# Placing every on-chip array of a fused recurrent-attention and ternary-FFN kernel at multiples of 64 bytes

## The chip, the cores and the metric

The kernel runs on 1 core of a Trainium2 chip. The metric is the device time of one execution in microseconds (us). The core has a matrix engine (TensorE, PE in the rows; its weight loads are a row of their own, PEld), VectorE (DVE), ScalarE (ACT), GpSimd (POOL), and SyncE (SP), which issues transfers here. Matrix products read both operands from the on-chip memory, 128 partitions with one address range each, and write banks of a separate accumulator memory.

## The reference

The input `x` is 16 sequences of 1,024 tokens with 256 features, in float32. Two branches read the same layer-normed `xn` and are added to `x`:

```python
xn = layernorm(x)
# branch 1: a gated linear recurrence over time
t   = (einsum(xn, W_U) * W_V).sum(-1) + xn @ W_toP        # 256 -> 128
Fg  = sigmoid(xn @ W_F)                                   # 256 -> 128
lam = sigmoid(Fg @ W_lam)                                 # 128 -> 64
s   = scan(s = lam * s + t @ B_mat)                       # along the tokens
h1  = (t + s @ C_mat) @ W_fromP                           # 128 -> 256
# branch 2: an FFN with ternary weights and a low-rank addition
h   = xn @ (tern(w_fc) * s1).T + gate * (xn @ v.T @ fast_b.T @ u.T)   # 256 -> 1024
h2  = (relu(h) ** 2) @ (tern(w_proj) * s2).T              # 1024 -> 256
out = x + h1 + h2
```

## The kernel before

The 16,384 tokens are cut into 32 tiles of 512. Features or hidden units lie on the 128 partitions and the 512 tokens of a tile along the free dimension, so a product's moving operand is a tile of 512 columns, or of 256 where tokens are the stationary side. To keep float32 accuracy at the faster float32r format, most values are split into a high part (`xT_h`, `q_h`, `t_h`, ...) and a low part, the rest (`xT_l`, `q_l`, `t_l`, ...), and each product is made of two or three matmuls.

Per tile `i`, in the order that the TensorE block writes out by hand:

- `hidden(i, k, h)` for h = 0 to 7 (L898, L899): four matmuls with a block of `tern1` stationary and `xT_h` or `xT_l` moving, one with `low_st` stationary and `z_st` moving, 512 columns each;
- behind h = 2, `gate_product` and `uz_product` of the next tile (L833, twelve matmuls of 512 columns, `wf_h`, `wf_l`, `uz_h` or `uz_l` stationary, `xT_h` or `xT_l` moving), then `from_product` (L887, twelve of 256 columns, `t_h` or `t_l` stationary and `wfrom_h` or `wfrom_l` moving);
- from h = 2 on `project(i, h - 2)` (L906), eight matmuls of 256 columns with a 128-token block of `q_h` or `q_l` stationary and `tern2` moving; the last two of a tile come in the next tile's h = 0 and 1;
- behind h = 5 `decay_product` (L867, L868) and behind h = 7 `t_product` (L833, six) and `c_product` (L877, L878) of the next tile.

ScalarE takes the ReLU out of the bank (L491), squares it (L497) and makes five of the eight high parts (L500). VectorE makes the low parts (L675 for `q_l`, L633 for `xT_l`, L664 for the lower half of `s_st`), the layer norm's statistics and normalisation two tiles ahead (L592, L612), the scan (L658), and the output (L681, then L692, which adds `xres` to `y_sb` into `obuf`). GpSimd works out mean and reciprocal deviation on 128x4 arrays (L396 to L411). SyncE loads `xbuf` (L314) and `xres` (L327, L347), stores `obuf`, and turns `xn` by way of device memory (`xblk` out, `xT` back, L333 and L335).

The start (about 50 us) loads the weights, makes them ternary and turns them with TensorE transposes against `ident` (L921 for the signs, L968 for `low_rep`, L847 for the first tiles' `xn`). Waits are semaphores written by hand; they name no address.

All 88 on-chip arrays come from one helper, `sb` (L83). They are placed one behind the other in the order in which L90 to L179 name them, each at the next multiple of 32 bytes of a partition. The first one, `wfc_nat`, starts at byte 16,512, which is 258 x 64. A partition's share of an array follows from its shape: `gate_all`, one float, takes 4 bytes, so `ident` behind it starts at 44,768, 32 bytes past a multiple of 64. Worked out in this way from the shapes:

| arrays, in order | bytes past a multiple of 64 | past a multiple of 256 |
|---|---|---|
| `wfc_nat` to `gate_all` (14) | 0 | 128 or 192 |
| `ident`, `sigmoid_ahead` | 32 | 224 |
| `tern1`, `tern2`, `low_st`, `wt_*`, `wf_*`, `uz_*`, `wlam_hl`, `cc_*`, `wfrom_*` | 0 | 0 |
| `s1` to `gate_s1` (small scales, and `s2_cols` to `s2_row_inv`) | 0; four of them 32 | several |
| `sign1` to `low_rep`, `xbuf`, `xres`, `stats` | 0 | 0 |
| `mean` to `newton` (12 arrays of 128x4) | 32 and 0 in turn | several |
| `xn`, `xblk`, `xT`, `xT_h`, `xT_l`, `fg*`, `decay_*`, `lam`, `s_seq`, `s_st`, `z_st`, `t_*`, `r_buf`, `q_*`, `y_sb`, `obuf` (22) | 32 | 224 |

Of the kernel before, what the change touches and what calls it, by code (L numbers as in the profile page):

```python
# [61 lines left out]
def build(nc, x, W_toP, W_U, W_F, W_V, W_lam, B_mat, C_mat, W_fromP, fast_b, w_fc, w_proj, u, v, gate, out):  # L62
# [18 lines left out]

    with ExitStack() as ctx:
        def sb(name, shape, dt=F32):  # L83
            return ctx.enter_context(nc.sbuf_tensor(name, shape, dt))

        def sem(name):
            return ctx.enter_context(nc.semaphore(name))


        wfc_nat = sb("wfc_nat", [P, H, D])  # L90
        wpj_nat = sb("wpj_nat", [P, KD, HID])
        wtop_nat = sb("wtop_nat", [P, KD, P])
        wu_nat = sb("wu_nat", [P, KD, P * AL])
        wv_all = sb("wv_all", [P, P * AL])
# [949 lines left out]
```

## Time and profile before

| | |
|---|---|
| median of 3 runs | 798.17 us (796.6 to 799.15) |
| profiled execution, its own time | 797.17 us |
| its span, first to last instruction | 795.4 us |
| busy in the span: TensorE, VectorE, ScalarE, GpSimd | 768.5, 620.5, 571.0, 222.0 us |
| mean granted TensorE clock | 0.997 |

The profile records one execution. Its span is 1.8 us shorter than its own time, and its own time is 1.0 us under the median of the three runs. Matmuls are pipelined: one may start before the one ahead of it has ended, so the pace of a stream is read from the differences between starts, and the length of a matmul row is more than its share.

### The profile page before, as it was taken

To read this page: it belongs to the slowest core of one execution; us is meant where nothing else is said; L and a number is where in the kernel's file an instruction comes from. 1 tells how busy PE (TensorE), PEld (TensorE's weight loads), DVE (VectorE), ACT (ScalarE), POOL (GpSimd) and SP (SyncE) were. 2 spreads that over 40 slices of the span, in tenths; PEclk is the share of its full clock that TensorE was granted. 3 is DMA by queue.
4 is the path that set the end of the run, shared out by engine and by line. 5 is a ranking of instruction groups with operands and counts; after the bars stand their busy time and mean duration, and the time that the engine had idled before them with its cause. 6 is when DMAs were issued, how large, how long until landed. Compare 5 with 4: busy or idle time off the path is not lost.

```text
span 795.4 us, 13715 instructions
## 1 busy us (share of the span) xinstructions
PE 768.5 (97%) x4512; PEld 674.5 (85%) x4512; DVE 620.5 (78%) x1134; ACT 571.0 (72%) x968; POOL 222.0 (28%) x721
## 2 busy tenths in 40 slices
PE   2889999999999999999999999999999999999996
PEld 2768888888888888888888888888888888888886
DVE  4778778787877878787877888787888778787764
ACT  3557877777787777787777778777777877777774
POOL 4242132333222233322233332323332132333000
PEclk9999999999999999999999999999999999999999
DMA  9103444334344433434433334443443444333211
GB/s 258 51 26 91 122 133 125 89 109 128 83 133 133 113 97 110 113 100 133 134 103 105 113 106 107 134 119 95 116 122 94 118 133 129 85 110 103 56 52 54
DMA packets 97223, 86.18 MB, mean 108 GB/s; under 512 B 7152, under 2 KB 88832, under 8 KB 97152
## 3 DMA queue, kind: packets, MB, share of 16 engines
q1 hardware_dynamic: 95232, 84.76, 38.8%
q10 hardware_dynamic: 1920, 0.54, 0.4%
q8 instruction: 36, 0.59, 0.3%
q14 instruction: 35, 0.29, 0.1%
HBM read 52.77 MB, written 32.51 MB: 107 GB/s over the span
## 4 chain that ended last, share of the span: by engine, by line
PE 95%; DVE 2%; issue 2%; POOL 1%; ACT 0%; SPq 0%; DVEq 0%; ACTq 0%
PE bank L906 30%; PE bank L898 30%; PE bank L833 17%; PE bank L899 7%; PE bank L887 6%; PE bank L877 1%; PE bank L868 1%; PE bank L878 1%; PE bank L867 1%; PE bank L956 0%; PE bank L847 0%; DVE xn L612 0%; DVE s_row_inv L787 0%; DVE sign L732 0%; DVE stats L592 0%
## 5 line engine op out<-in xcount | busy, mean ns | idle before, releaser
L491 ACT ACTIVATE r_buf<-bank,s 128x512 f32<-128x512 f32 x256 | 175.0, 684 | 149.7 <-PE bank L899 147.5
L906 PE MATMUL bank<-tern,q_h 128*128 128x256 f32 x1024 | 251.9, 281 | 0.9 <-DVE q_l L675 0.9
L906 PE MATMUL bank<-tern,q_l 128*128 128x256 f32 x1024 | 250.6, 279 | 0.0
L675 DVE TENSOR_TENSOR q_l<-q_buf,q_h 128x512 fp32r<-128x512 f32 x256 | 173.9, 689 | 52.1 <-ACT q_h L500 45.7
L898 PE MATMUL bank<-xT_h,tern 128*128 128x512 f32 x512 | 202.0, 395 | 0.4 <-ACT low_st L543 0.4
L906 PEld LDWEIGHTS bank<-tern,q_h 128*128 128x128 f32 x1024 | 192.7, 188 | 11.4 <-DVE q_l L675 1.1
L898 PE MATMUL bank<-xT_l,tern 128*128 128x512 f32 x512 | 202.1, 395 | 0.0
L906 PEld LDWEIGHTS bank<-tern,q_l 128*128 128x128 f32 x1024 | 192.2, 188 | 9.9
L497 ACT ACTIVATE q_buf<-r_buf 128x512 f32<-128x512 f32 x256 | 162.2, 633 | 8.2
L396 POOL TENSOR_TENSOR mean<-stats 128x4 f32<-128x4 f32 x32 | 6.9, 217 | 395.7 <-DVE stats L592 389.4
L898 PEld LDWEIGHTS bank<-xT_h,tern 128*128 128x128 f32 x512 | 96.2, 188 | 14.1 <-ACT low_st L543 0.8
L898 PEld LDWEIGHTS bank<-xT_l,tern 128*128 128x128 f32 x512 | 96.0, 187 | 12.6
L899 PE MATMUL bank<-z_st,low_st 128*128 128x512 f32 x256 | 101.1, 395 | 0.0
L500 ACT ACTIVATE q_h<-r_buf 128x512 fp32r<-128x512 f32 x160 | 98.6, 616 | 0.0
L612 DVE TENSOR_SCALAR xn<-xbuf,mean,rstd 128x256 f32<-128x256 f32 x128 | 44.3, 409 | 53.7 <-POOL rstd L411 53.7
L633 DVE TENSOR_TENSOR xT_l<-xT,xT_h 128x512 fp32r<-128x512 f32 x60 | 38.8, 687 | 41.1 <-ACT xT_h L461 41.1
L408 POOL TENSOR_TENSOR newton<-rstd 128x4 f32<-128x4 f32 x96 | 45.2, 471 | 81.9 <-DVE rstd L597 76.9
L899 PEld LDWEIGHTS bank<-z_st,low_st 128*128 128x128 f32 x256 | 48.1, 188 | 11.1
L592 DVE BATCH_NORM_STATS2 stats<-xbuf 128x6 f32<-128x256 f32 x128 | 44.7, 412 | 7.8 <-DMA xbuf<-L_attn_x 7.8
L673 DVE CAST q_h<-q_buf 128x512 fp32r<-128x512 f32 x96 | 40.4, 421 | 4.3 <-ACT q_buf L497 3.3
L681 DVE TENSOR_TENSOR y_sb<-bank,s_row 128x512 f32<-128x512 f32 x64 | 40.9, 681 | 1.3 <-PE bank L906 1.3
L409 POOL TENSOR_TENSOR newton<-newton,var_half 128x4 f32<-128x4 f32 x96 | 39.8, 414 | 7.5
(140 smaller groups left out, 1208.3 us busy)
## 6 DMA issues: line engine op xcount, KB each, us to landing
xbuf<-L_attn_x SPq DMA_DIRECT2D x128, 128.0 KB, 3.9
xres<-L_attn_x SPq DMA_DIRECT2D x32, 512.0 KB, 4.5
out<-obuf SPq DMA_DIRECT2D x31, 512.0 KB, 3.2
turned<-xblk SPq DMA_DIRECT2D x120, 128.0 KB, 2.5
xT<-turned SPq DMA_DIRECT2D x30, 512.0 KB, 4.2
wfc_nat<-L_ffn_w_fc SPq DMA_DIRECT2D x1, 1024.0 KB, 9.8
wpj_nat<-L_ffn_w_proj SPq DMA_DIRECT2D x1, 1024.0 KB, 10.0
wu_nat<-L_attn_W_U SPq DMA_DIRECT2D x1, 512.0 KB, 6.6
```

The source lines that it names most:

```text
L408: link(tt(newton[:, :], rstd[:, :], rstd[:, :], ALU.mult))
L491: act.activation(r_buf[:, h % 2, :], p_bank[h % 2][:, :], ACT.Relu, scale=s1[:, h:h + 1]).then_inc(r_done, 1)
L497: act.activation(q_buf[:, h % QR, :], r_buf[:, h % 2, :], ACT.Square).then_inc(q_done, 1)
L500: act.activation(q_h[:, h % QR, :], r_buf[:, h % 2, :], ACT.Square).then_inc(qh_act_done, 1)
L592: dve.bn_stats(stats[:, c, :], xbuf[:, k % 2, c, :]).then_inc(bn_done, 1)
L612: dve.tensor_scalar(to, row, mean[:, c:c + 1], rstd[:, c:c + 1], ALU.subtract, ALU.mult).then_inc(xn_done, 1)
L675: dve.tensor_tensor(q_l[:, h % QR, :], q_buf[:, h % QR, :], q_h[:, h % QR, :], ALU.subtract).then_inc(ql_done, 1)
L833: ins = pe.matmul(dst, w, m, start=start and n == 0, stop=stop and n == 3 * len(parts) - 1)
L887: pe.matmul(dst, t[:, toks], w[:, :], start=(c % 2 == 0 and n == 0), stop=False, skip_group_check=True)
L898: pe.matmul(dst, tern1[:, kd, cols], m[:, k % 2, kd, :], start=(kd == 0 and m is xT_h), stop=False)
L899: pe.matmul(dst, low_st[:, cols], z_st[:, k % 2, :], start=False, stop=True).then_inc(p_ready, 1)
L906: ins = pe.matmul(dst, m[:, h % QR, c * P:(c + 1) * P], tern2[:, h, :], start=False, stop=(h == H - 1 and m is q_l), skip_group_check=True)
```

## The change

Every array made by `sb` is asked for at a multiple of 64 bytes instead of the default of 32.

```diff
     with ExitStack() as ctx:
         def sb(name, shape, dt=F32):
-            return ctx.enter_context(nc.sbuf_tensor(name, shape, dt))
+            return ctx.enter_context(nc.sbuf_tensor(name, shape, dt, align_bytes=64))
```

The order of the arrays stays. By the same arithmetic as above, the first 14 arrays stay where they are and the other 74 move up: `ident` by 32 bytes, `tern1` to `wfrom_l` by 64, `sign1` to `stats` (with `xbuf` and `xres`) by 320, `xn` and all behind it by 736. All 88 then start at a multiple of 64. Past a multiple of 256, `tern1` to `wfrom_l` and `sign1` to `stats` go from 0 to 64 bytes, and `xn` to `obuf` from 224 to 192. The banks of the accumulator memory are made by another call and stay.

## Rows read from the trace of the kernel before

**Rows 1.** The page, part 1: busy time, share of the span, instructions
```profile
PE 768.5 (97%) x4512; PEld 674.5 (85%) x4512; DVE 620.5 (78%) x1134; ACT 571.0 (72%) x968; POOL 222.0 (28%) x721
```

**Rows 2.** Chain that ended last, in order of time: start us, us, what
```profile
50.83 2.80 PE bank L833 x12
...
750.83 2.80 PE bank L833 x12
```

**Rows 3.** Waits of PE, 60 to 795.4 us: us, times, longest
```profile
PE bank L906 <- DVE q_l L675: 0.9, 1, 0.9
```

**Rows 4.** Timeline of PE inside a tile: start us, us, what
```profile
404.87 0.28 PE L906 MATMUL bank<-tern,q_h 128*128 128x256 f32 x1
...
405.80 0.40 PE L898 MATMUL bank<-xT_h,tern 128*128 128x512 f32 x1
406.96 0.28 PE L906 MATMUL bank<-tern,q_h 128*128 128x256 f32 x1
```

**Rows 5.** Timeline of PE in the start
```profile
22.41 0.63 PE L833 MATMUL bank<-xT_h,wf_l 128*128 128x512 f32 x1
22.84 0.63 PE L833 MATMUL bank<-xT_h,wf_h 128*128 128x512 f32 x1
```

**Rows 6.** Groups by line and shape: busy us, mean ns, idle before
```profile
L906 PEld LDWEIGHTS bank<-tern,q_h 128*128 128x128 f32 x1024 | 192.7, 188 | 11.4 <-DVE q_l L675 1.1
L898 PEld LDWEIGHTS bank<-xT_l,tern 128*128 128x128 f32 x512 | 96.0, 187 | 12.6
L675 DVE TENSOR_TENSOR q_l<-q_buf,q_h 128x512 fp32r<-128x512 f32 x256 | 173.9, 689 | 52.1 <-ACT q_h L500 45.7
L692 DVE TENSOR_TENSOR obuf<-y_sb,xres 128x512 f32<-128x512 f32 x64 | 41.1, 681 | 0.0
L700 DVE TENSOR_TENSOR wu_nat<-wu_nat,wv_all 128x512 f32<-128x512 f32 x2 | 1.3, 688 | 0.0
L451 ACT ACTIVATE t_h<-bank 128x512 fp32r<-128x512 f32 x32 | 19.2, 599 | 28.7 <-PE bank L878 28.6
L540 ACT ACTIVATE tern<-bank 128x512 fp32r<-128x512 f32 x4 | 2.3, 597 | 0.5 <-PE bank L921 0.5
L399 POOL TENSOR_TENSOR mean<-mean,c_half 128x4 f32<-128x4 f32 x32 | 6.4, 200 | 2.5
L402 POOL TENSOR_TENSOR m_dif<-m_dif,c_quarter 128x4 f32<-128x4 f32 x32 | 6.4, 199 | 2.5
```

**Rows 7.** One tile's stretch: busy time of each engine, clock, DMA
```profile
400.66:424.00 23.34, 23.34 (x140) 20.54 (x139) 18.79 (x35) 17.34 (x30) 6.89 (x22) 1.00 0.41 114
```

**Rows 8.** Timeline of DVE and PEld ahead of the c product
```profile
416.76 0.68 DVE L664 TENSOR_TENSOR s_st<-s_seq,s_st 64x512 fp32r<-64x512 f32 x1
...
417.93 0.19 PEld L877 LDWEIGHTS bank<-s_st,cc_h 128*128 128x128 f32 x1
```

**Rows 9.** DMA issues (KB each, median us to landing), and DVE's wait for one
```profile
xres<-L_attn_x SPq DMA_DIRECT2D x32, 512.0 KB, 4.5
xT<-turned SPq DMA_DIRECT2D x30, 512.0 KB, 4.2
DVE stats L592 <- DMA xbuf<-L_attn_x: 7.8, 1, 7.8
```

**Rows 10.** Timeline of the first us: tile 0's x loads and statistics
```profile
0.74 1.82 SPq L314 DMA_DIRECT2D xbuf<-L_attn_x  x4
...
7.76 1.41 DVE L592 BATCH_NORM_STATS2 stats<-xbuf 128x6 f32<-128x256 f32 x4 [7.76 <-DMA xbuf<-L_attn_x]
```

**Rows 11.** The start: pieces of its chain, and its last stretch (as rows 7)
```profile
10.79 0.20 POOL mean L399
...
44.00:48.00 4.00, 3.25 (x16) 2.50 (x16) 3.90 (x10) 2.39 (x4) 0.00 (x0) 0.71 0.00 0
```

**Rows 12.** Single lines of transposes: duration ns min/median/max, first and last start
```profile
L847 PE MATMUL bank<-ident,xn x16: 273/376/474, 17.8 to 48.2; 128*128 128x128 f32 x16
...
L968 PE MATMUL bank<-ident,low_rep x8: 272/272/273, 33.3 to 34.1; 128*128 128x128 f32 x8
```

## The prediction

> **What bounds the kernel now.** Four views tell it, read in this order. The page's busy shares come first: TensorE is busy for 768.5 of 795.4 us, VectorE for 620.5, ScalarE for 571.0 [rows 1]. A busy TensorE may still be waiting inside, so next comes the chain that ended last, in order of time. There the reader is to look at one recurring piece, the twelve matmuls of L833 (the gate and uz products of the next tile). They start at 50.83 us, once a tile from there, and for the last time at 750.83 [rows 2]: 30 steps in 700.00 us, so 23.333 us a tile. Third, the waits from 60 us on: TensorE has a single one, 0.9 us [rows 3]. So from tile 0 to tile 30 the time is the matmul stream, and nothing else. Tiles 0 to 31 at that pace make 746.7 of the 795.4 us; 48.7 us are start and end.
>
> Fourth, the timeline inside a tile. A tile has 62 matmuls of 512 columns (12 in the gate and uz products, 6 in the t product, 2 each in the decay and c products, 40 in `hidden`) and 76 of 256 (12 from `from_product`, 64 from `project`): 31,744 + 19,456 = 51,200 columns in 23,333 ns, 0.4557 ns a column. Both kinds keep that pace: the eight matmuls of 256 columns from 404.87 to 405.80 take 0.93 us, 116 ns each, and the five of 512 from 405.80 to 406.96 take 1.16 us, 232 ns each [rows 4]. This matters below, since the two kinds stand differently in memory. The granted clock there is 1.00, 2.4 GHz [rows 7].
>
> **The change, part by part.** By the shapes, 34 of the 88 arrays start at an odd multiple of 32 bytes: twelve small ones, and `xn` and every array behind it, `xT_h`, `xT_l`, `z_st`, `t_h`, `q_h`, `q_l` and `obuf` among them. After the change none does. The first 14 stay where they are, the others move up by 32 to 736 bytes. No instruction is added, removed or reordered, no wait changes, no transfer changes its size. So the price is the change of each instruction's duration, which I take from pairs of rows that already stand on either side.
>
> *Moving operands.* In `hidden` and all L833 products the moving operand (`xT_h`, `xT_l`) is off the 64 and the stationary one (`tern1`, `wf_h`) is on it; in `project` and `from_product` it is the reverse: moving `tern2`, `wfrom_h` on, stationary `q_h`, `t_h` off. The pace per column is the same [rows 4]: 116 × 2 = 232. A cost of moving operands off the 64 would make the 512-column matmuls dearer per column. I take 0. Bounds: the rows that stand apart for this shape are in the start, where 512 columns take 0.43 us [rows 5]. That is the pace of 1.2 GHz, the lower of the clock's two levels, with nothing on top: 512 / 1.2 = 427 ns. At 2.4 GHz the same would be 213, and 233 is 20 ns above. If all 20 ns (10 for 256 columns) came from whichever operand is off, the change would give back 62 × 20 + 76 × 10 = 2,000 ns a tile, 64 us in 32 tiles. That is the lower end. The upper end is in the second rival.
>
> *Weight loads.* Stationary on the 64 (`tern1`): 187 ns; off it (`q_h`): 188 [rows 6]. 0.
>
> *VectorE, ScalarE, GpSimd.* Subtractions of 128x512 with all arrays off: 689 ns; with all on: 688. ScalarE's copy out of a bank takes 599 ns into an array off the 64 and 597 into one on it. GpSimd's 128x4 products: 200 ns with both operands off, 199 with both on [rows 6]. One kind of row shows a difference: L692, which reads `y_sb` (off) and `xres` (on), takes 681 against 688 or 689 for two operands of one kind. After the change it has two of one kind: 64 × 8 ns = 0.5 us on VectorE, of which a tile bears 16 ns. The cover: VectorE is busy for 18.8 of a tile's 23.3 us, ScalarE for 17.3 [rows 7]. One of the tightest hand-overs of a steady tile is `s_st`: VectorE's last write begins at 416.76 and lasts 0.68, TensorE loads the weights of the c product at 417.93 [rows 8], 0.49 us later. With that cover gone, each further ns a tile would cost 32 ns. 0, with 0 to 0.5 us as bounds.
>
> *Transfers.* These could lose. `xbuf` and `xres`, which start at a multiple of 256 bytes now, come to lie 64 bytes behind one; `xblk`, `xT` and `obuf` go from 224 to 192 bytes behind one. The x loads are issued two tiles ahead; VectorE waited for one only once, for tile 0's, 7.8 us [rows 9]. These loads are issued from 0.74 us on and the first statistics start at 7.76 [rows 10], so about 7.0 us of the start hang on them. The nearest two rows are loads of 512 KB from a boundary (`xres`, 4.5 us to landing) and from 224 bytes behind one (`xT`, 4.2) [rows 9]: off the boundary isn't dearer, though the pieces differ too. I take 0: in the tiles two tiles' time covers it, and in the start the 0.3 of 4.5 us bound it at 7% of 7.0, 0.5 us either way.
> The Trainium skill ("DMA: Bandwidth & Descriptors", How a descriptor splits into AXI transactions) speaks against the change here: a transaction must start at a multiple of 256 bytes, and a descriptor that doesn't fetches unused bytes first. An estimate from its table: 1,024 bytes of an x load take 32 beats from a boundary and 34 from 64 behind it, while 1,024 bytes of a store go from 39 to 38. Those 6% of the 7.0 us would make the sum 797.6 us, and the rows make it 797.2. The two rows above don't bear the rule out, and no others here test it.
>
> *The start.* Its chain goes through GpSimd's small products from 10.79 us on [rows 11], whose arrays all move; 199 against 200 ns gives 0. TensorE's clock falls in the start, to a mean of 0.71 between 44 and 48 us [rows 11], after VectorE's long operations left it idle. A small shift can move this fall. The 0.29 missing over 4 us are 1.2 us of work, which bounds it either way. I take 0.
>
> **The sum.** 0 + 0 + 0 + 0 + 0 leaves the profiled execution at its own 797.17 us (span 795.4, and 1.8 around it). That is 1.0 us below the median of the three runs, 798.17, whose ends are 796.6 and 799.15. The forecast is for such a median: 798.2 us. About 0.3%, 2.4 us, is what a measurement of this kernel can tell from no change.
>
> **The rivals.**
>
> *The stream gets faster* (734 us). The 20 ns above 213 would be the price of an operand off the 64, moving or stationary, and vanish. 798.2 − 64 = 734; the tile would take 21.3 us, still above VectorE's 18.8, so TensorE would still set the pace. For it: every matmul of the steady tiles has just one operand off. Against it: the two kinds have different operands off, of different lengths in relation to the columns (128 columns of weights beside 256 or 512), and yet the same pace to within 1 ns. 3 in 100.
>
> *The two reads clash* (some 805 us, slower). Today the two operands of each steady matmul stand on opposite halves of 64 bytes; afterwards both are on the same. If the stream and the weight load beside it then meet, each matmul pays. The only price for two operands on the same half is VectorE's 688 against 681, 1.1%: of 746.7 us that is 8 us. It decides from 2.4 us / 4,416 matmuls = 0.54 ns a matmul on. Against it: at the full clock TensorE's transposes with `ident` and `xn` (both off) take 273 ns, with `ident` and `low_rep` (opposite) 272 [rows 12]; that is a shorter shape at half the column rate, so it doesn't exclude it. 4 in 100.
>
> *The start shifts* by more than 2.4 us: the fall of the clock goes, or a second comes, and the first loads come earlier or later. 795 or 801 us. For it: the three runs differ by 2.5 us already. Against it: the fall alone is worth 1.2 us and the loads 0.5. 3 in 100 for either sign, and 1 each for the scatter of the runs alone.
>
> *The change has no effect on placement* (the request is ignored): the time of no change, in the forecast.
>
> **How the numbers follow.** Forecast, no change within 0.3%: 84 in 100. Faster: 3 for the stream, 3 + 1 for the start and the scatter, 1 for a small gain that I see no row for, 8 in 100. Slower: 4 + 3 + 1 = 8 in 100. The range is 795.6 to 801.0: down from the forecast by the 1.2 us of the clock, the 0.5 of the loads and some 0.9 of scatter, up by the same and the 0.5 of VectorE's L692, and rounded. The two rivals of the stream, 7 in 100 together, stay outside.
>
> **What would show it.** Right: the twelve L833 matmuls again 23.33 us apart, 116 and 232 ns in the tile, weight loads of 188, no wait of TensorE after 60 us but that at the end, L692 at 688 instead of 681. Wrong: a step other than 23.33, which is the stream (rivals one and two, by its sign); a step of 23.33 with another first L833 start than about 50.8, which is the start; a new wait of TensorE for VectorE, which is the cover of 0.49 us gone.

## The result, and the profile after

| | before | after |
|---|---|---|
| median of 20 runs | 797.21 us (795.76 to 799.41) | 799.82 us (797.55 to 801.72) |
| ratio of times, after to before | | 1.003, 95% interval 1.0018 to 1.0041 |
| profiled execution, its own time and span | 797.17, 795.4 us | 801.49, 799.7 us |
| mean granted TensorE clock | 0.997 | 0.991 |

The changed kernel is 0.3% slower, 2.6 us in the medians. The time lies in the predicted range; the slowdown lies right at the bound called no change, and clear of zero.

The page of the changed kernel: busy time by engine, and the granted clock in 40 slices of 20 us. TensorE is busy for 2.9 us more than in [rows 1], in the same 4,512 matmuls, and the third slice has a lower clock.

```profile
PE 771.4 (96%) x4512; PEld 679.8 (85%) x4512; DVE 621.0 (78%) x1134; ACT 571.3 (71%) x968; POOL 221.8 (28%) x721
...
PEclk9979999999999999999999999999999999999999
```

The chain that ended last, in order of time (start, length, what). The first line is tile 0's normalisation.

```profile
16.71 1.39 DVE xn L612 x4
...
53.42 2.79 PE bank L833 x12
76.80 2.80 PE bank L833 x12
...
755.01 2.80 PE bank L833 x12
```

Thirty tiles take 755.01 − 53.42 = 701.59 us, 23.386 us a tile against 23.333 in [rows 2]. That is 0.053 us a tile, 1.6 us of the 4.3 us between the two spans. The other 2.6 us are older than tile 1: the first line with L833 starts at 53.42 instead of 50.83.

Between the two, TensorE waits for nobody. Its waits from 60 us to the end, in the changed kernel, are the one of [rows 3]:

```profile
PE bank L906 <- DVE q_l L675: 0.9, 1, 0.9
```

So the 0.053 us are in the pace of the matmuls themselves. The timeline of TensorE inside a tile shows where: eight narrow matmuls (256 columns; the wide ones have 512) from 408.26 to 409.21 take 0.95 us, 119 ns each, where [rows 4] had 0.93.

```profile
408.26 0.28 PE L906 MATMUL bank<-tern,q_h 128*128 128x256 f32 x1
...
409.21 0.39 PE L898 MATMUL bank<-xT_h,tern 128*128 128x512 f32 x1
```

Ten ns on one row are the rounding of the view. So I took the difference of successive starts for each of the 138 matmuls of a tile, and its mean over 30 steady tiles (ns for one matmul; a tile's step repeats to within 15 ns after the change and 2 ns before):

```
                       before   after   count   change of a tile
hidden (wide)          232.40   231.25    40      -46 ns
gate, uz (wide)        233.40   232.92    12       -6
t (wide)               232.64   229.87     6      -17
decay, c (wide)        233.53   235.00     4       +6
project (narrow)       117.15   118.72    64     +100
from_product (narrow)  117.43   118.64    12      +15
step of a tile         23,333   23,386            +53
```

The wide matmuls became cheaper (all but the four of decay and c), the narrow ones dearer, and the difference is left over. (The six parts, each rounded, sum to 52.)

The groups of lines of the changed kernel that answer to [rows 6]: busy us, mean ns, idle before.

```profile
L906 PEld LDWEIGHTS bank<-tern,q_h 128*128 128x128 f32 x1024 | 192.8, 188 | 10.6 <-DVE q_l L675 1.1
L675 DVE TENSOR_TENSOR q_l<-q_buf,q_h 128x512 fp32r<-128x512 f32 x256 | 173.9, 689 | 56.5 <-ACT q_h L500 53.2
L898 PEld LDWEIGHTS bank<-xT_l,tern 128*128 128x128 f32 x512 | 96.7, 189 | 12.6
L692 DVE TENSOR_TENSOR obuf<-y_sb,xres 128x512 f32<-128x512 f32 x64 | 41.2, 683 | 0.0
```

Weight loads and VectorE stay: 188 and 188, 187 and 189, 689 and 689, 681 and 683 ns.

The start, in windows of 4 us (busy time and count of TensorE, weight loads, VectorE, ScalarE, GpSimd; granted clock; DMA share, GB/s):

```profile
44.00:48.00 4.00, 3.61 (x14) 2.66 (x14) 3.90 (x8) 2.14 (x4) 0.06 (x1) 0.50 0.00 0
48.00:52.00 4.00, 3.83 (x13) 3.43 (x14) 3.34 (x8) 1.44 (x3) 1.40 (x9) 0.50 0.45 131
```

The clock is at its lower level, 0.50, through both; in [rows 11] it was 0.71 in the first. It fell at about 42 us and rose at about 52; in the kernel before it fell at about 43 and rose at about 46. The second window in the kernel before, where it was back at 1.00:

```profile
48.00:52.00 4.00, 4.00 (x21) 3.24 (x20) 2.98 (x9) 3.36 (x6) 2.00 (x11) 1.00 0.41 131
```

TensorE began 21 matmuls there, and 13 after the change. This is most of the 2.6 us; 0.3 of them are there by the first normalisation already (16.71 against 16.39). Whether it belongs to the change is a question for the experiments.

### The profile page after: what moved, and what is told of

Read it like the earlier page. It is cut to its first block, busy times and chain, and to the rows that moved or that the text cites. A ratio compares the mean times of both kernels' runs of the same rounds, so it can differ in the third digit from the quotient of the medians.

```text
span 799.7 us, 13715 instructions
## 1 busy us (share of the span) xinstructions
PE 771.4 (96%) x4512; PEld 679.8 (85%) x4512; DVE 621.0 (78%) x1134; ACT 571.3 (71%) x968; POOL 221.8 (28%) x721
## 4 chain that ended last, share of the span: by engine, by line
PE 94%; issue 2%; DVE 2%; POOL 1%; ACT 0%; SPq 0%; DVEq 0%; ACTq 0%
PE bank L906 30%; PE bank L898 30%; PE bank L833 17%; PE bank L899 7%; PE bank L887 6%; PE bank L877 1%; PE bank L867 1%; PE bank L868 1%; PE bank L878 1%; PE bank L847 0%; PE bank L956 0%; DVE xn L612 0%; DVE s_row_inv L787 0%; DVE sign L732 0%; DVE stats L592 0%
## 5 line engine op out<-in xcount | busy, mean ns | idle before, releaser
L906 PE MATMUL bank<-tern,q_h 128*128 128x256 f32 x1024 | 254.5, 281 | 0.9 <-DVE q_l L675 0.9
L906 PE MATMUL bank<-tern,q_l 128*128 128x256 f32 x1024 | 254.4, 282 | 0.0
```

Of the source, the lines that this page charges most:

```text
L906: ins = pe.matmul(dst, m[:, h % QR, c * P:(c + 1) * P], tern2[:, h, :], start=False, stop=(h == H - 1 and m is q_l), skip_group_check=True)
```

## The experiments

Three questions: which of the moved arrays carries the 0.21% of the stream (1.7 us in 32 tiles), why, and whether the start belongs to the change. The theories of the pace were, at first: two reads on the same half of 64 bytes clash (the second rival; A in the expectations below), one operand's own place has a price (B), the 0.05 us a tile are chance of one execution (C), or another engine's accesses get in the way. Theory D, the distance between the two operands, came with dist. In the first three kernels the change is cut into its parts by filler arrays that only move what follows.

**x64: the x loads alone.** `xbuf` and `xres` go 64 bytes past the boundary, as in the change; `stats` and all behind it stay.

```diff
+        sb("pad_a", [P, 16])
         xbuf = ...; xres = ...
+        sb("pad_b", [P, 48])
         stats = ...
```

> Only xbuf and xres move, from a multiple of 256 bytes to 64 bytes behind one; every matmul operand keeps its place to a multiple of 256. Theory A (a matmul's pace depends on whether its two operands stand on the same half of 64 bytes) and theory B (it depends on the place of one operand alone): a tile step of 23.333 us as before. Theory of the loads (the loss is in the start, by dearer x loads): landing of xbuf 4.2 us instead of 3.9 and of xres 4.8 instead of 4.5, first statistics 0.2 us later, gate product of tile 0 up to 0.8 us later. Time 797.5 to 798.0 if the loads cost 0.3 to 0.8 us and the stream the rest of the 2.6 us; about 799.8 if the loads are the whole of it; 797.2 if they cost nothing.

Median 797.83 us against 798.33; ratio 0.9992 (0.9976 to 1.0009). No price that can be measured. The granted clock of its profiled execution was 0.85, so only its transfers and first microseconds are read: its loads of `xbuf` land after 4.2 us, as in the changed kernel, against 3.9 to 4.1 in the eight profiled kernels with `xbuf` on the boundary.

**act0 and w32: both operands on one half.** In act0 a filler of 32 bytes ahead of `xn` moves `xn` to `obuf` from 224 to 0 past a multiple of 256; the weights stay at 0. In w32 the weights move to 32 and `xn` to `obuf` stay at 224.

```diff
 # act0
+        sb("pad_a", [P, 8])
         xn = sb("xn", [P, CH * D])
 # w32
+        sb("pad_a", [P, 8])
         tern1 = sb("tern1", [P, KD, HID], F32R)
 ...
+        sb("pad_b", [P, 56])
         s1 = sb("s1", [P, H])
```

> A pad of 32 bytes ahead of xn: xn and all behind it go from 224 bytes behind a multiple of 256 to 0; weights, xbuf and xres stay. Both operands of every matmul of a tile are then on a multiple of 64 (and of 256). Theory A: as after the change, five matmuls of hidden 1.15 us instead of 1.16, eight of project 0.951 instead of 0.938, a step of 23.387 us, 798.9 us in all. Theory B, the moving operand's place: hidden 1.15 us (its moving operand is now on), project 0.938 (its moving operand stays), a step of 23.24 us, some 794 us. Theory B, the stationary operand's place: hidden 1.162, project 0.951, a step of 23.45 us, some 801 us. Theory C (the stream's 0.05 us a tile is chance of one execution): 23.333 us.

> tern1 to wfrom_l move by 32 bytes, all behind them by 256, so that only these weights change their place to a multiple of 256 (from 0 to 32). Both operands of every matmul of a tile are then off the 64, on the same half. Theory A: 23.387 us a step, hidden 1.15, project 0.951, as after the change. Theory B, moving: hidden unchanged at 1.162, project changed. Theory B, stationary: hidden changed, project unchanged at 0.938. Theory C: 23.333.

act0: 797.8 us, ratio 0.9997 (0.9982 to 1.0013). w32: one run, 798.18 us. Their chains, in order of time, act0 first (its filler moves the line numbers by one, w32's by two):

```profile
51.30 2.75 PE bank L834 x12
...
751.33 2.72 PE bank L834 x12
```

```profile
49.47 2.99 PE bank L835 x12
...
751.66 2.80 PE bank L835 x12
```

act0 has a step of 23.334 and w32 one of some 23.40 us. In act0 the operands are on the same half of 64 bytes, as in the changed kernel, and the step is that of before. But the starts show that nothing stood still: `hidden` 231.5, gate and uz 226.75, `project` 119.2, `from_product` 119.4 ns. So wide and narrow matmuls move by up to 3%, in opposite directions, and cancel to within 1 ns a tile by chance. In w32, on one half too, the step is 67 ns longer. The clash of halves falls: three placements with both operands on one half have steps of 23.334, 23.387 (the change) and 23.400 us. A price of each operand's own place can't be judged from these.

**micro: TensorE alone.** 28 blocks of 64 matmuls, two stationary blocks in turn, each block of matmuls at another pair of places, no other engine at work.

```python
wt[:, off_w // 4 + 128 * (j % 2) : ... + 128]   # stationary
mv[:, off_m // 4 : off_m // 4 + n]              # moving, n = 512 or 256
```

> No reference computation: TensorE alone runs blocks of 64 matmuls, each with its own weight load, on copies of x, with stationary and moving operand at chosen bytes behind a multiple of 256, for 512 and for 256 columns. Theory A: at 256 columns (0,0) and (32,32) take 118.9 ns a matmul and (0,32) and (32,0) 116.7; at 512 columns 230.5 against 233.3. Theory B: the blocks fall into two groups by one of the two offsets alone. If neither matters without the other engines at work, all blocks of a length take the same, 233.3 and 116.7 ns, and the difference is one of contention with VectorE, ScalarE and the transfers.

The timeline of some of the blocks (start, length, what; the places are in the text). A pace is the difference of two starts by 64.

```profile
19.05 14.70 PE L94 MATMUL bank<-mv,wt 128*128 128x512 f32 x64
33.59 15.10 PE L96 MATMUL bank<-mv,wt 128*128 128x512 f32 x64
48.52 15.09 PE L98 MATMUL bank<-mv,wt 128*128 128x512 f32 x64
63.45 14.70 PE L100 MATMUL bank<-mv,wt 128*128 128x512 f32 x64
77.99 7.84 PE L102 MATMUL bank<-mv,wt 128*128 128x256 f32 x64
85.67 7.71 PE L104 MATMUL bank<-mv,wt 128*128 128x256 f32 x64
93.21 7.73 PE L106 MATMUL bank<-mv,wt 128*128 128x256 f32 x64
...
108.44 15.09 PE L110 MATMUL bank<-mv,wt 128*128 128x512 f32 x64
123.36 15.04 PE L112 MATMUL bank<-mv,wt 128*128 128x512 f32 x64
138.24 7.63 PE L114 MATMUL bank<-mv,wt 128*128 128x256 f32 x64
145.70 7.76 PE L116 MATMUL bank<-mv,wt 128*128 128x256 f32 x64
153.30 14.99 PE L118 MATMUL bank<-mv,wt 128*128 128x512 f32 x64
...
279.26 7.42 PE L136 MATMUL bank<-mv,wt 128*128 128x256 f32 x64
286.52 7.85 PE L138 MATMUL bank<-mv,wt 128*128 128x256 f32 x64
...
309.33 7.70 PE L144 MATMUL bank<-mv,wt 128*128 128x256 f32 x64
316.87 7.75 PE L146 MATMUL bank<-mv,wt 128*128 128x256 f32 x64
```

With the stationary and the moving operand at (0, 0), (0, 32), (32, 0) and (32, 32) bytes past a multiple of 256, wide matmuls take 14.54 / 64 = 227, 233, 233 and 227 ns. So in these four pairs it isn't the place of one operand alone that has the price: moved together they cost the same, moved apart they cost more. For the narrow ones it is the other way: 120.0 at (0, 0), 117.8 at (0, 32). The two pairs of places of this change, narrow: before (224, 0) 116.6 ns, L114; after (192, 64) 118.7 ns, L116, +2.1 where the kernel's `project` shows +1.6. Wide: before (0, 224) 233.2, L110; after (64, 192) 232.4, L112, −0.8 where `hidden` shows −1.2. TensorE alone gives both signs, so contention with other engines isn't needed for them.

**dist: the distance between the two operands.** TensorE alone again, one stationary block, the moving operand at 0, the stationary one from 0 to 1,008 bytes in steps of 16.

> No reference computation: TensorE alone, blocks of 20 matmuls with one and the same stationary block each time; the moving operand stays on a multiple of 256 bytes, the stationary one moves behind its own in steps of 16 bytes over 1,024, once for 512 columns and once for 256. New theory D (the pace is set by the distance between the two operands' addresses, not by the half of 64 bytes or the place of either): between 226.7 and 233.4 ns for 512 columns and between 113.3 and 120.0 for 256, as in the run before, in a pattern over the distance that repeats. If only multiples of 64 mattered (theory A), two levels, by whether the distance is a multiple of 64.

The paces repeat every 256 bytes in all four rounds, to 0.1 ns, distance 0 aside (up to 0.6). In ns, by the distance of the stationary operand in bytes, from 0 to 240:

```
         0     16    32    48    64    80    96    112
wide   226.7 226.7 233.3 233.4 233.5 232.0 234.3 233.3
narrow 119.7 118.4 118.1 117.8 113.3 119.1 117.3 120.0
        128   144   160   176   192   208   224   240
wide   233.1 233.1 233.3 229.6 233.3 233.3 233.3 226.7
narrow 118.7 118.5 119.8 118.1 117.7 116.7 116.6 117.3
```

The change takes the wide pair from a distance of 32 to one of 128, 233.3 to 233.1 ns, and the narrow pair from 224 to 128, 116.6 to 118.7. By this sweep the narrow ones should lose some 76 × 2.1 = 160 ns a tile and the wide ones gain little: sign right, size not. And some pairs come out otherwise in micro at the same distance (wide at 192: 228.8 there with the moving operand at 64, 233.3 here with it at 0; micro also has two stationary blocks in turn). Nor is it the two stationary blocks alone: within micro, narrow matmuls take 113.4 ns at (64, 0), L136, and 117.8 at (0, 192), L144, and both pairs are 64 apart modulo 256. Distance decides much of it, but not the whole.

**stream64: the matmul operands alone.** The change's places for all weights and for `xn` to `obuf`; `xbuf`, `xres` and the small arrays stay as before.

```diff
+        sb("pad_64", [P, 16])
         tern1 = sb("tern1", [P, KD, HID], F32R)
 ...
+        sb("pad_192", [P, 48])
         s1 = sb("s1", [P, H])
 ...
+        sb("pad_224", [P, 56])
         xn = sb("xn", [P, CH * D])
```

> The change's places for the matmul operands alone: tern1 to wfrom_l on 64 behind a multiple of 256, xn and all behind it on 192, while xbuf, xres and the small arrays keep their places of before. Theory D: a step of 23.387 us as after the change, 30 x 0.054 = 1.6 us more over the steps, and 1.7 over 32 tiles: 0.2% over before. First normalisation at 16.4 to 16.5 us, as with the x loads on the boundary (16.7 with the change). If the slower result came from the loads or the start, no difference from before.

799.98 us, ratio 1.0021 (1.0008 to 1.0035). Its chain:

```profile
52.59 2.77 PE bank L833 x12
...
754.18 2.80 PE bank L833 x12
```

701.59 us for 30 tiles, the same as the changed kernel, and the same paces by kind to 0.1 ns. So the places of the matmul operands carry the stream's part of the loss; 0.0021 × 798 = 1.7 us is what 32 tiles of 0.053 us make.

**all256: everything on the boundary.** If 64 bytes bring nothing, does 256?

```diff
-            return ctx.enter_context(nc.sbuf_tensor(name, shape, dt))
+            return ctx.enter_context(nc.sbuf_tensor(name, shape, dt, align_bytes=256))
```

> Every array at a multiple of 256 bytes. All transfers then start on a boundary: landing of xbuf 3.9 us, xres 4.5, xT 3.9, first normalisation at 16.4 to 16.5 us. The operands' distance is a multiple of 256, as with the pad of 32 bytes ahead of xn, if the pattern repeats every 256 bytes: step 23.333 us and the time of before. If it repeats only at 512 or more, another step, between 23.2 and 23.5 us, 793 to 803 us.

797.49 us, ratio 0.9998 (0.9982 to 1.0014); the step is 23.333 us, with the paces of act0. Alignment as such buys nothing; all operands at distance 0 is one more distance. The two kernels place their arrays at different addresses, but at the same ones modulo 256, and so do stream64 and the change: each pair has the same paces, so in these it is the place modulo 256 that counts.

**order: the tile's own sequence on TensorE alone.** The 138 matmuls of a tile in the kernel's order, three tiles at each of six placements.

> No reference computation: TensorE alone, without any other engine at work, runs matmuls in the order of a tile (62 of 512 columns, 76 of 256), three tiles at each of the six placements tried so far, then a unit of five matmuls of hidden and eight of project, three times at each of 256 pairs of places for the narrow matmuls' operands. Theory D, reads of TensorE alone: steps of 23.333 (before), 23.387 (the change), 23.333 (pad ahead of xn), 23.400 (weights by 32), 23.240 (tern2 at 160) and 23.146 us (tern2 at 192, rest at 0), as in the full kernel, to within some 0.02. If the other engines' accesses had a part, TensorE alone would be faster, down to 62 x 226.7 + 76 x 113.3 = 22,666 ns in the last. In the units: 5 x 226.7 + 8 x 113.3 = 2,040 ns at best, 2,084 as in the last placement.

The timeline of one place inside each tile (the 12 gate and uz products with the `hidden` ahead of them), for before's places (the first two lines), the change's (the next two), and those of `best` below (the last two):

```profile
40.26 4.12 PE L91 MATMUL bank<-g_x,g_tern 128*128 128x512 f32 x17
63.59 4.12 PE L91 MATMUL bank<-g_x,g_tern 128*128 128x512 f32 x17
...
110.33 4.11 PE L91 MATMUL bank<-g_x,g_tern 128*128 128x512 f32 x17
133.72 4.11 PE L91 MATMUL bank<-g_x,g_tern 128*128 128x512 f32 x17
...
390.16 4.03 PE L91 MATMUL bank<-g_x,g_tern 128*128 128x512 f32 x17
413.31 4.03 PE L91 MATMUL bank<-g_x,g_tern 128*128 128x512 f32 x17
```

Steps of 23.33, 23.39 and 23.15 us. By the starts of the matmuls, the last step at each placement, beside the kernel's own: before 23.334 and 23.333, change 23.389 and 23.387, act0 23.341 and 23.333, w32 23.394 and 23.400, tern2_160 23.240 and 23.240, best 23.146 and 23.147. This is the run that settles where the time is: no data arrives meanwhile, no other engine reads or writes, and TensorE alone gives the kernel's step to within 8 ns at every placement.

The units of five and eight, the second half of this run, missed: over the 256 pairs of places a unit takes 2,065 to 2,127 ns (from the start of the second to that of the third), never the 2,040 that the sweep's best paces would give, and 2,097 at the places of `best`, where 2,084 was expected.

**best and tern2_160: can the distances be chosen?** From the sweep: in `best`, `tern2` and `wfrom` stand at 192 and all other operands at 0, so that the wide distance is 0 and the narrow one 64, the cheapest (226.7 and 113.3). In tern2_160, `tern2` and `wfrom` are at 160 and `xn` to `obuf` stay at 224.

```diff
 # best; tern2_160 has 40, 24, 40, 24 and no pad4
+        sb("pad0", [P, 48])
         tern2 = sb("tern2", [P, H, D], F32R)
+        sb("pad1", [P, 16])
         low_st = sb("low_st", [P, HID], F32R)
 ...
+        sb("pad2", [P, 48])
         wfrom_h = sb("wfrom_h", [P, D], F32R)
 ...
+        sb("pad3", [P, 16])
         s1 = sb("s1", [P, H])
 ...
+        sb("pad4", [P, 8])
         xn = sb("xn", [P, CH * D])
```

> Places chosen by the distances measured on TensorE alone: all 512-column operands and the stationary q and t at a multiple of 256, tern2 and wfrom_h, wfrom_l at 192 behind one. Then stationary minus moving is 0 in the 512-column matmuls (226.7 ns), 64 in the 256-column ones (113.3 ns), 64 again where tern1 is loaded beside the last matmul of project, and 0 where q is loaded beside the last of hidden. Theory D: 62 x 226.7 + 76 x 113.3 = 22,666 ns a step, 0.667 us less, 32 x 0.667 = 21 us: 776 to 777 us, unless VectorE's hand-overs (0.43 to 0.49 us of room at s_st) begin to hold TensorE up. If the pace of the full kernel doesn't follow these distances: 23.33 us a step, 797.

> Of the arrays only tern2, wfrom_h and wfrom_l change their place to a multiple of 256, from 0 to 160; xn and all behind it stay on 224. Theory D: project and from_product at distance 64 take 113.3 ns a matmul instead of 116.6 to 117.2, hidden and the L833 products at distance 32 keep 233.3; 62 x 233.3 + 76 x 113.3 = 23,076 ns, give or take 60 for the neighbours at the seams, so some 0.26 us a step and 8 us in all: 789 us.

`best` beats both kernels: 791.95 us, ratio to before 0.9924 (0.9905 to 0.9944). Its chain, and TensorE's waits from 60 to 790 us:

```profile
51.45 2.81 PE bank L833 x12
74.69 2.72 PE bank L833 x12
...
745.94 2.72 PE bank L833 x12
```

```profile
PE bank L906 <- DVE q_l L675: 0.9, 1, 0.9
```

The steady step is 23.147 us, 0.187 less than before. That is 28% of what the sweep promised (0.667): wide matmuls of the gate products take 226.9 ns as expected, those of `hidden` 230.4, and the narrow ones 117.3 instead of 113.3. Still no wait, so it isn't VectorE that holds it back. tern2_160: one run, 794.76 us, step 23.240 us where 23.08 was expected. The sweep's paces are those of long uniform rows; in the kernel five wide and eight narrow matmuls alternate, and the paces come out otherwise. `order` has the same: it is the sequence, not the kernel's other engines.

**order2 and place: search the sequence itself.** order2 is `order` at 60 placements, two tiles each. place puts the best of them, moved by 16 bytes, into the full kernel.

> No reference computation: TensorE alone again in the order of a whole tile, two tiles at each of 60 placements: the 30 that were fastest in the short units, and 15 of them with the stationary operands of the 512-column matmuls at 16 and at 240 instead of 0. Theory D: all steps between 22,666 and some 23,450 ns, since each is a mix of the paces measured; the best one below the 23,146 of tern2 at 192, by the units at 8 x 34 = 0.27 us less, 22.88. If the seams decide more than the distances, no placement falls below 23.1.

> The full kernel at the distances of the fastest of the 60 placements that TensorE ran alone (22,667 ns a tile): 512-column stationary operands and q and t at a multiple of 256, tern2 and wfrom at 64 behind one, xT, fg, s_st and z_st at 16 behind one. Theory D: 22,667 ns a step, every wide matmul 226.7 ns and every narrow one 113.3; 32 x 0.666 = 21.3 us less than before, 776 to 777 us. VectorE's 18.8 us and ScalarE's 17.3 us a tile stay below the step, but hand-overs with 0.43 us of room may begin to wait: up to 0.3 us a tile, 786 us. If the full kernel's seams behave otherwise than TensorE alone: near the 23.15 us of the last placement, 791 us.

order2, by the starts: from 22,667 to 23,467 ns a tile, 3.5% apart. The best has the wide stationary operand at 240, `tern2` at 48, the wide moving one at 0 and `q` at 240: every wide matmul takes 226.7 ns and every narrow one 113.3, also where the kinds change (62 × 226.7 + 76 × 113.3 = 22,666).

```diff
 # place (the fillers that matter; 16-byte steps from xT_h on)
+        sb("pad0", [P, 16])          # tern2 to 64, so wfrom too (pad2)
+        sb("pad4", [P, 8])           # xn to 0
+        sb("pad5", [P, 4])           # xT_h to 16
+        sb("pad6", [P, 60])          # t_h, q_h to 0
```

In the full kernel, place kept the distances (240 and 192), but both operands moved by 16 bytes: 797.58 us, ratio 0.9988 (0.9975 to 1.0001), step 23.307 us instead of 22.667; wide 231.6, narrow 117.7 ns. The expectation failed. What differs from order2's best is the place of all four operands, 16 bytes further at the same distances: the moving ones at 16 instead of 0 (wide) and 64 instead of 48 (narrow), the stationary ones at 0 instead of 240. micro's pair of that wide kind, (0, 16), takes 231.7 ns where the sweep has 226.7 at the same distance. That the place counts beyond the distance is shown for one narrow pair, (64, 0) against (0, 192) in micro. That this is what cost place its gain is argued, not shown: TensorE alone didn't run the shifted placement, and the full kernel didn't run the unshifted one.

## Why the prediction was right or wrong

**The bound** was right: before and after, the time from tile 0 to tile 30 is the matmul stream without a wait, and the change is felt only where it touches that stream.

**The step that failed is "moving operands: 0".** The term measured +0.053 us a tile, 1.7 us in 32 tiles, 65% of the 2.6 us between the medians; stream64, with this part alone, gave the same 0.21%. The prediction saw that wide and narrow matmuls stand differently in memory, and took their equal pace per column [rows 4] as evidence that place has no price. It was a coincidence of two prices: 232.4 ns is 19 above 512 columns at 2.4 GHz, 117.15 is 10.5 above 256, and either excess changes with place (226.7 to 234.3 wide, 113.3 to 120.0 narrow). Two kinds with the same pace don't exclude a cause that both have. What would have shown the price is one kind at two distances; the kernel before had that only in the transposes, 273 and 272 ns [rows 12], in another shape. That the time still lies in the range is in part luck: the range was added up from the clock, the loads, scatter and L692, and the stream's 1.7 us, for which it had nothing, happened to fit in.

**The rivals.** "The stream gets faster", the removal of the 20 ns, didn't happen: no placement took away more than 6.7 of them, and after the change `hidden` gave back about 1. "The two reads clash" named the right pair of operands, and the sign; its cause was wrong (with both operands on one half, act0 and all256 lose nothing and w32 0.067 us a tile), and its size: 52 / 138 = 0.4 ns a matmul, below the 0.54 from which it was to decide. (Its 1.1% should be 1.0%: 7 ns of 681, 7.7 us.) "The change has no effect on placement" is excluded by stream64, whose places were put by hand and whose paces are those of the change.

**Weight loads, VectorE, ScalarE, GpSimd: 0** was right. 188 and 188, 689 and 689, and no new wait of TensorE. The one effect that was priced, L692 at 688, came out at 683.

**Transfers: 0** was right for the time, and too sure in its reading. The DMA issues of the changed kernel (KB each, median us to landing):

```profile
xbuf<-L_attn_x SPq DMA_DIRECT2D x128, 128.0 KB, 4.2
xres<-L_attn_x SPq DMA_DIRECT2D x32, 512.0 KB, 4.8
...
xT<-turned SPq DMA_DIRECT2D x30, 512.0 KB, 4.0
```

`xres` had 4.5 and `xT` 4.2 [rows 9]. The Trainium skill ("DMA: Bandwidth & Descriptors", How a descriptor splits into AXI transactions) gave the prediction its estimate that these x loads would be dearer by 6%, 34 beats for 32; the page speaks of bytes that are fetched, while in these loads it is the place written that moves. This trace agrees in sign: `xbuf` 4.2 in both kernels with it 64 bytes past the boundary and 3.9 to 4.1 in the eight others, about +4%; `xres` 4.7 and 4.8 there and 4.5 to 4.7 in the others. The comparison of `xres` with `xT`, which the prediction used against the rule, mixed two kinds of transfer. In the time no run shows it (x64: a ratio of 0.9976 to 1.0009): two tiles hide it, and tile 0's statistics start at 8.02 and 8.09 us with it, 7.76 to 8.03 without.

**The start: 0, bounded by 1.2 us** had too narrow a bound. The first L833 step of the profiled kernels starts at 49.47 (w32), 50.83 (before), 51.30, 51.30, 51.45, 52.59, 52.69 (all256), 52.88 and 53.42 us (after). That is 4 us, and follows no placement: act0 and all256 have the same stream and differ by 1.4 us. It goes with how long the clock stays at its lower level: some 3 us in the four that start between 50.8 and 51.5, 7 in the three between 52.5 and 52.9, 10 after the change (w32, the earliest, has 7, but its fall came some 5 us sooner). The prediction took one execution's fall as the bound of the term. The runs of one kernel scatter by the same 4 us, 795.76 to 799.41 and 797.55 to 801.72. So the 2.6 us between the two profiled starts may be no more than such draws.

The interval of the ratio is 1.4 to 3.3 us, and the stream's 1.7 lie inside it. The other 0.9 of the 2.6 us between the medians are for the most part such draws too. Of the 20 runs before, two took more than 798.6 us; of the kernel's 75 other runs on record, beside the experiments and on several chips, 32 did (one of 3,922 us left out). The median of all 95 is 797.82 us. From there to 799.82 it is 2.0 us, of which 1.7 are the stream's. Whether the change shifts the start by the rest stays open.

The sum of the range was off as well: its own terms put the upper end at 798.2 + 1.2 + 0.5 + 0.9 + 0.5 = 801.3 us, where 801.0 stands; the measured 799.82 lies below both.

**Open** stays why a pace depends on the places of the two operands modulo 256 bytes, why a sequence of both kinds has other paces than long rows of one, and what the 226.7 ns have above 213.

## What to carry to other kernels

- When one engine streams without a wait, the places of its two operands relative to each other can be worth a per cent, and rounder numbers aren't better: 64 bytes lost 0.2% in the stream, 256 changed nothing, a chosen distance (`tern2` and `wfrom` at 192, the rest at 0) gained 0.8%.
- An equal cost of two kinds of instruction isn't proof that a property has no price: it may be two prices that match. Read paces from differences of starts by kind, over many tiles, since sums hide parts that cancel (act0: −3% and +2%, sum 0).
- What the engine does can be tried on the engine alone, but in the kernel's own sequence: long uniform rows promised over three times what the kernel gave, and the tile's order predicted six placements within 8 ns.

## What the runs showed of the hardware

TensorE alone, fed from the on-chip memory, has a pace that depends on where the stationary and the moving operand lie relative to each other. With the moving operand on a multiple of 256 bytes the pattern repeats every 256 bytes of the stationary one: 226.7 to 234.3 ns for 512 columns and 113.3 to 120.0 ns for 256, at a granted clock of 1.0. The Trainium skill ("SBUF — State Buffer", Who interferes with whom) says that TensorE reads its two operands through independent ports and waits for nobody. Of other engines that holds here: with them at work and without, the step is the same to 8 ns. But the two operands aren't without effect on each other: for 512 columns (0, 0) and (32, 32) take 227 ns and (0, 32) and (32, 0) 233. By what path, no run shows.
